# One attention stage of a decoder kernel: scores in four row groups of 32 rows, heads attended one by one, and a new order of its units

**Profiler page.** The page is one execution under the profiler, slowest core; times in us unless marked ns, Lnnn a source line. Parts: engine busy times, 40 slices in busy tenths (PEclk is TensorE's granted clock), DMA queues, the critical chain, the costliest instruction groups (busy, mean ns, idle before and its releaser), DMA issues. The chain is left out here.

```text
span 1042.1 us, 15443 instructions
## 1 busy us (share of the span) xinstructions
PE 866.7 (83%) x5568; PEld 666.6 (64%) x5568; DVE 569.6 (55%) x1421; ACT 448.8 (43%) x877; POOL 268.4 (26%) x239
## 2 busy tenths in 40 slices
PE   4996997799987997889986998979985647799865
PEld 3874885747775786736774886736673435557753
DVE  3547463468727574358826674357823333378425
ACT  2322322277634422358744422357742202387522
POOL 3003002155422101246503101245601102165201
PEclk9966987989997997989998997989996957899977
DMA  8200000000000000000000000000000000000000
GB/s 302 98 1 11 1 1 10 11 2 1 2 1 1 14 1 11 11 1 2 1 2 0 12 1 11 1 0 2 1 1 0 11 0 1 1 1 2 1 1 10
DMA packets 11561, 14.01 MB, mean 13 GB/s; under 512 B 1365, under 2 KB 10330, under 8 KB 11098
## 3 DMA queue, kind: packets, MB, share of 16 engines
q1 hardware_dynamic: 11482, 12.99, 3.6%
HBM read 11.94 MB, written 1.05 MB: 12 GB/s over the span
## 5 line engine op out<-in xcount | busy, mean ns | idle before, releaser
L1525 POOL TENSOR_TENSOR rstd<-rstd,minus_half 128x2 f32<-128x2 f32 (+1 forms) x48 | 37.7, 788 | 269.5 <-DVE rstd L1692 269.5
L1275 POOL TENSOR_TENSOR even<-even 128x512 f32<-128x512 f32 x64 | 81.0, 1266 | 86.3 <-issue 78.2
L1173 ACT ACTIVATE even<-ps,D_nb 128x128 f32<-128x128 f32 (+1 forms) x256 | 86.6, 421 | 21.0 <-DVE D_nb L1233 16.0
L1160 ACT ACTIVATE D_sw<-ps 32x512 f32<-32x512 f32 x128 | 75.3, 588 | 17.8 <-PE ps L1047 10.7
L1047 PE MATMUL ps<-even,D_w_sb 128*128 128x512 f32 x128 | 77.2, 695 | 3.6 <-ACT even L1152 3.5
L501 PE MATMUL ps<-odd 96*128 96x33 f32 x512 | 67.5, 289 | 6.7 <-DVE x L576 6.7
L501 PEld LDWEIGHTS ps<-odd 96*128 96x128 f32 x512 | 66.1, 208 | 9.8 <-DVE x L576 5.5
L458 PE MATMUL ps<-A_kT,even 128*128 128x96 f32 x512 | 70.1, 294 | 0.0
L458 PEld LDWEIGHTS ps<-A_kT,even 128*128 128x128 f32 x512 | 67.7, 210 | 3.2 <-issue 3.2
L1180 ACT ACTIVATE even<-ps 128x768 f32<-128x768 f32 x64 | 51.9, 812 | 37.3 <-PE ps L1073 36.6
L1073 PEld LDWEIGHTS ps<-pack_A_sb,even 128*128 128x128 f32 x384 | 42.6, 143 | 38.4 <-issue 33.5
(11 more groups left out here) (258 smaller groups left out, 1883.4 us busy)
## 6 DMA issues: line engine op xcount, KB each, us to landing
C_wi_sb<-in_C_wi SPq DMA_DIRECT2D x1, 2048.0 KB, 7.8
C_wo_sb<-in_C_wo SPq DMA_DIRECT2D x1, 2048.0 KB, 12.2
x<-in_x SPq DMA_DIRECT2D x5, 256.0 KB, 2.9
ctx<-in_ctx SPq DMA_DIRECT2D x4, 256.0 KB, 2.9
D_w_sb<-in_D_w SPq DMA_DIRECT2D x1, 1024.0 KB, 13.6
out<-ysum SPq DMA_DIRECT2D x4, 256.0 KB, 2.3
even<-in_F_w SPq DMA_DIRECT2D x2, 256.0 KB, 3.1
D_wv_sb<-in_D_wv SPq DMA_DIRECT2D x1, 512.0 KB, 14.4
```

Source lines behind the costliest of these rows:

```text
L1160: ins = act.activation(D_sw[dst, kind, :], ps[src, proj_bank(n), :], ACT.Copy, scale=-1.0)
L1173: ins = act.activation(D_p[:, u % 2, hh, keys], ps[:, 2 + 2 * (u % 2) + hh, keys], ACT.Exp, bias=D_nb[:, u % 2, t, hh:hh + 1])
L1275: pool.tensor_tensor(D_qk[:, hp % 2, kind, :], D_t[:, kind, 0, :], D_t[:, kind, 1, :], ALU.add)\
```

**Starting point.**

| | before |
|---|---|
| time, median of 3 runs (lowest, highest) | 1043.63 us (1042.65, 1046.34) |
| profiled execution: its time, its span | 1043.93 us, 1042.1 us |
| PE busy | 866.7 us (83%) |
| PE weight loads | 666.6 us (64%) |
| DVE busy | 569.6 us (55%) |
| ACT busy | 448.8 us (43%) |
| POOL busy | 268.4 us (26%) |
| mean granted TensorE clock | 0.887 |

**Computes.**

```python
q = (hidden_states @ Wq.T + bq) * (1.0 / np.sqrt(d))      # d = 8, h = 16
k = hidden_states @ Wk.T + bk
v = hidden_states @ Wv.T + bv
cq = q.reshape(b, nc, w, h, d)                             # w = 32
ck3 = _chunk3(k.reshape(b, nc, w, h, d))                   # chunk before, own, next
scores = jnp.einsum('bcxhd,bcyhde->bcxhey', cq, ck3).reshape(b, s, h, 3 * w)
...                                                        # -inf outside, at the first and last chunk
probs = jax.nn.softmax(scores, axis=-1)
attn = jnp.einsum('bcwhpd,bcdhep->bcwhe', cp, cv3)
```

**Modification.** The masked query copies are 4 rather than 16, with the rows of 128 channels split into four groups of 32: a score matmul of one group contracts over its 32 rows. The four groups write to four banks, and both chunks of a unit share the bank of a group, so that a unit's scores use banks 0 to 3 and not two of four; the scores of a unit wait for the softmax subtraction of the unit before. All copies are made on ACT. Attend is one matmul for each head and chunk with 32 query columns, 8 value channels and a column of ones, and writes the 32 queries' rows directly; fold_heads and the mask of own heads fall away. The loop of a unit has the order scores of u+2, attend u, turn u+1, instead of turn u, fold of u-1, scores of u+2, attend u; ACT and DVE follow it.

```diff
-    c["qscale"] = (ch[:, None] // HD == np.arange(HEADS)) * (1.0 / np.sqrt(HD))
+    c["qscale"] = (ch[:, None] % 32 // HD == np.arange(4)) * (1.0 / np.sqrt(HD))
...
-        A_v = odd([WIN, ROWS * SEQ // CHUNK, GROUPS, 33])
-        A_p = odd([128, 2, CPU, GROUPS, WIN])
+        A_v = odd([WIN, ROWS * SEQ // CHUNK, HEADS, HD + 1])
+        A_p = odd([128, 2, GROUPS, CPU, WIN])
...
-        A_q = even([128, TOK // CHUNK, HEADS, CHUNK])
+        A_q = even([128, TOK // CHUNK, 4, CHUNK])
...
         def start_A_scalar_heads(act, p):
-            for h in range(HEADS // 2):
-                ins = act.activation(A_q[:, 0:8, h, :], A_qr[:, 0:SEQ].rearrange("p (c q) -> p c q", q=CHUNK), ACT.Copy,
+            for h in range(4):
+                ins = act.activation(A_q[:, :, h, :], A_qr[:].rearrange("p (c q) -> p c q", q=CHUNK), ACT.Copy,
                                      scale=qscale[:, h:h + 1])
...
         def stages_AB_scalar(act, q, p, pieces):
             if q is not None:
                 exps(0)
+                turn_copy(0)
                 exps(1)
             for u in range(A_UNITS):
-                if q is not None:
-                    ...                                     # copies of unit u
                 for i in range(3):
-                    if i == 2 and q is not None and u + 2 < A_UNITS:
-                        exps(u + 2)
                     if pieces[3 * u + i]:
                         pieces[3 * u + i]()
+                    if i == 1 and q is not None:
+                        if u + 1 < A_UNITS:
+                            turn_copy(u + 1)
+                        if u + 2 < A_UNITS:
+                            exps(u + 2)
...
         def A_scores(pe, p, u):
-            pe.wait_ge(*A_sub(p, max(u - 1, 0)))
-            for c in range(CPU):
-                ...
-                bank = 2 * (u % 2) + c
-                for g in range(GROUPS):
-                    mm = pe.matmul(ps[:, bank, WIN * g:WIN * g + WIN],
-                                   A_q[:, CPU * u + c, 4 * g:4 * g + 4, :].rearrange("p h q -> p (h q)"),
-                                   A_kT[:, r, CHUNK * cc:CHUNK * cc + WIN], start=side is None,
-                                   stop=side is None or g == GROUPS - 1)
+            pe.wait_ge(*A_sub(p, u))
+            ...                                             # edge masks: four of 96 columns for an edge chunk
+            for c, r, cc in chunks:
+                for g in range(GROUPS):
+                    group = slice(32 * g, 32 * g + 32)
+                    mm = pe.matmul(ps[:, g, WIN * c:WIN * c + WIN],
+                                   A_q[group, CPU * u + c].rearrange("p h q -> p (h q)"),
+                                   A_kT[group, r, CHUNK * cc:CHUNK * cc + WIN], start=not edges, stop=True,
+                                   skip_group_check=True)
...
-        def fold_heads(pe, q, u):
-            ...
             def attend(u):
-                pe.wait_ge(*A_y_sb(q, u))
+                pe.wait_ge(*A_o_sb(q, max(u - 1, 0)))
                 for c in range(CPU):
                     pe.wait_ge(*A_pT_sb(q, CPU * u + c + 1))
-                    for g in range(GROUPS):
-                        col = 33 * (GROUPS * c + g)
-                        mm = pe.matmul(ps[:, 6, col:col + 33], A_pT[:, u % 2, c, g, :], A_v[:, CPU * u + c, g, :],
-                                       start=True, stop=True)
+                for h in range(HEADS):
+                    g, j = divmod(h, 4)
+                    for c in range(CPU):
+                        to = 64 * (u % 2) + 32 * c
+                        mm = pe.matmul(ps[to:to + 32, 6, (HD + 1) * h:(HD + 1) * h + HD + 1],
+                                       A_pT[:, u % 2, c, g, 32 * j:32 * j + 32], A_v[:, CPU * u + c, h, :],
+                                       start=True, stop=True, tile_position=(0, to))
...
+            if q is not None:
+                A_scores(pe, q, 1)
+                turn(0)
             for u in range(A_UNITS):
-                turn(u); piece 3u; fold_heads(u - 1); A_scores(u + 2); piece 3u + 1; attend(u); piece 3u + 2
+                A_scores(u + 2); piece 3u; attend(u); piece 3u + 1; turn(u + 1); piece 3u + 2
...
-        def start_A_gpsimd(pool, p): ...                    # queries by head of the second row
-        def start_A_vector_heads(dve, p): ...               # 8 of 16 heads of the first row
-        def residual_A(dve, q, u): ...
-            def own_heads(u): ...
+            def normalise_A(u):
+                dve.wait_ge(*A_o_ps(q, u + 1))
+                half = slice(64 * (u % 2), 64 * (u % 2) + 64)
+                o = ps[half, 6, 0:HEADS * (HD + 1)].rearrange("p (h k) -> p h k", k=HD + 1)
+                link(dve.reciprocal(A_rs[half, :], o[:, :, HD]))
+                dve.tensor_tensor(A_o[half, :].rearrange("p (h d) -> p h d", d=HD), o[:, :, 0:HD],
+                                  A_rs[half, :].unsqueeze(2).to_broadcast([64, HEADS, HD]), ALU.mult)\
+                   .then_inc(A_o_sb.sem, 1)
+                dve.wait_ge(*A_o_sb(q, u + 1))
+                dve.tensor_tensor(x0[half, u // 2, :], A_o[half, :], x0[half, u // 2, :], ALU.add).then_inc(A_y_sb.sem, 1)
```

More of the change, by code:

```diff
@@ L60, in shape_constants @@
     ch = np.arange(128)
-    c["qscale"] = (ch[:, None] // HD == np.arange(HEADS)) * (1.0 / np.sqrt(HD))
-    c["own"] = np.arange(128)[:, None] // CHUNK == np.arange(4)
-    c["fold"] = np.arange(128)[:, None] % CHUNK == np.arange(CHUNK)
+    c["qscale"] = (ch[:, None] % 32 // HD == np.arange(4)) * (1.0 / np.sqrt(HD))
     q = np.arange(128) % CHUNK
@@ L158, in packed @@
             return whole, views
-        pack_A, (ident, A_wq, A_wk, A_wv, A_bq, A_bk, qscale, own, fold) = packed("pack_A", 9)
+        pack_A, (ident, A_wq, A_wk, A_wv, A_bq, A_bk, qscale) = packed("pack_A", 7)
         even.restart(A_Q_WORDS)
@@ L316, in decoder @@
         A_q_sb = signal("A_q_sb", 1)
-        A_q_act, A_q_dve, A_q_pool = signal("A_q_act", 1), signal("A_q_dve", 1), signal("A_q_pool", 2)
+        A_heads_ok = signal("A_heads_ok", 1)
         A_k_sb, A_v_sb = signal("A_k_sb", 1), signal("A_v_sb", 4)
@@ L324, in decoder @@
         A_o_ps, A_o_sb = signal("A_o_ps", A_UNITS), signal("A_o_sb", A_UNITS)
-        A_y_ps, A_y_sb = signal("A_y_ps", A_UNITS), signal("A_y_sb", A_UNITS)
+        A_y_sb = signal("A_y_sb", A_UNITS)
         x1_ok = signal("x1_ok", ROWS)
@@ L396, in start_A_scalar_heads @@
             act.wait_ge(*A_q_sb(p, 1))
-            for h in range(HEADS // 2):
-                ins = act.activation(A_q[:, 0:8, h, :], A_qr[:, 0:SEQ].rearrange("p (c q) -> p c q", q=CHUNK), ACT.Copy,
+            for h in range(4):
+                ins = act.activation(A_q[:, :, h, :], A_qr[:].rearrange("p (c q) -> p c q", q=CHUNK), ACT.Copy,
                                      scale=qscale[:, h:h + 1])
-            ins.then_inc(A_q_act.sem, 1)
+            ins.then_inc(A_heads_ok.sem, 1)
         def stages_AB_scalar(act, q, p, pieces):
@@ L407, in exps, with turn_copy @@
                 act.activation(A_p[:, u % 2], A_p[:, u % 2], ACT.Exp).then_inc(A_exp.sem, 1)
+            def turn_copy(u):
+                act.wait_ge(*A_o_ps(q, max(u - 1, 0)))
+                for c in range(CPU):
+                    act.wait_ge(*A_pT_ps(q, CPU * u + c + 1))
+                    act.activation(A_pT[:, u % 2, c].rearrange("p g k -> p (g k)"), ps[0:WIN, 4 + c, :], ACT.Copy)\
+                        .then_inc(A_pT_sb.sem, 1)
             if q is not None:
                 exps(0)
+                turn_copy(0)
                 exps(1)
             for u in range(A_UNITS):
-                if q is not None:
-                    act.wait_ge(*A_o_ps(q, max(u - 1, 0)))
-                    for c in range(CPU):
-                        act.wait_ge(*A_pT_ps(q, CPU * u + c + 1))
-                        act.activation(A_pT[:, u % 2, c].rearrange("p g k -> p (g k)"), ps[0:WIN, 4 + c, :], ACT.Copy)\
-                            .then_inc(A_pT_sb.sem, 1)
                 for i in range(3):
-                    if i == 2 and q is not None and u + 2 < A_UNITS:
-                        exps(u + 2)
                     if pieces[3 * u + i]:
                         pieces[3 * u + i]()
+                    if i == 1 and q is not None:
[3 more added lines that the diff above has]
+                            exps(u + 2)
         def start_A_tensor_qk(pe, p, x=x0, come=None):
@@ L447, in A_scores @@
         def A_scores(pe, p, u):
-            pe.wait_ge(*A_sub(p, max(u - 1, 0)))
-            for c in range(CPU):
-                r, cc = chunk_of(u, c)
-                bank = 2 * (u % 2) + c
[L453 to L456, removed]
-                for g in range(GROUPS):
-                    mm = pe.matmul(ps[:, bank, WIN * g:WIN * g + WIN],
-                                   A_q[:, CPU * u + c, 4 * g:4 * g + 4, :].rearrange("p h q -> p (h q)"),
```

(92 more changed lines are left out.)

7 lines of the change are left out of this document (1 added, 6 removed).

**Effect.** Run time went down by 3.6%.

| | before | after |
|---|---|---|
| time, median of 4 runs (lowest, highest) | 1044.99 us (1042.65, 1048.42) | 1007.91 us (1003.67, 1012.43) |
| profiled execution: its time, its span | 1043.93 us, 1042.1 us | 1007.38 us, 1005.6 us |
| PE busy | 866.7 us | 815.6 us |
| mean granted TensorE clock | 0.887 | 0.857 |
| time at the low clock (1.2 of 2.4 GHz) | 236 us | 287 us |

The kernel takes 0.9643 of the time of before (95% interval 0.9592 to 0.9695), 3.6% less. The granted clock has two levels, so a mean of 0.857 over 1005.6 us is 2 x (1 - 0.857) x 1005.6, or 287 us, at the low one. The four executions after the change spread over 9 us, and so do the clocks: 1003.67 us at 0.859, 1012.43 us at 0.850.

A forecast was written before the change was run, and what follows sets the result against it. TensorE was taken to set the pace in A, alone and beside B, at 5.28 us a unit of pair 0. From 1044.99 us, -42 (units) - 14 (starts) + 0 to 8 gave about 990 us, 8 times in 10 between 965 and 1022.

The forecast's parts named there:

- the attention alone: Units of A without B beside it: each was to gain 1.2 us at full clock, more at half clock.
- the start of pair 1: Start of A for pair 1: 5 us gained, as first scores no longer wait 3.13 us for DVE's queries by head.
- the units beside B and their starts: A beside B: 1.2 us gained a unit at full clock, plus 2 us for each of two starts within F.
- Scores in four row groups cost 0.5 us a unit at the full clock: Scores of a unit of A: from about 1.75 us to 0.5 us, 1.2 less, if four groups halve the load pace again.
- The step from loads in two row groups 0.05 us apart to four at half of that: Weight loads for scores: D's two alternating groups ran 0.05 us apart; four groups were assumed to halve that again.
- Attend stays at 1.7 us: Attend in a unit of A: 64 instructions instead of 16, 27 ns each for 32 weight columns, about 1.7 us.
- The slow side case: Attend at 0.07 us an instruction, 4.5 us a unit: +38 over 32 units, less 14, about 1067 us; slower by over 0.3%: 0.07.
- ScalarE's copies: ACT's copies directly before attend in a unit of A were to hold it some 0.4 to 0.5 us.
- Each of 32 units gains 1.2 us, more at the low clock: All 32 units of A: net 1.2 us each at full clock, more at half clock, about 42 us in all.
- The new order gives back 0 to 8 us, and less work may lower the granted clock: Loss against the gains: 0 to 8 us in the sum; less PE work may lower the granted clock, without its own figure.
- The single set of score banks gives back some microseconds: In the order of the B pieces, whose own chain now ends some waits: some microseconds given back.
- The starts of the attention for pairs 0 and 1 gain 5 us each: Starts of A: first scores and softmax wait less, 5 us for each of pairs 0 and 1, within 14 us for all starts.

**Why the prediction was right, and where it overstated the gain.**

The forecast was 990 us with a range of 965 to 1022; the kernel takes 1007.9 us. The gain was 37 us (3.6%) where 54 were forecast.

In what follows A is the first attention, B the cross attention beside which most of it runs, E the second cross attention and F the feed-forward layer; pairs 0 to 3 are the pairs of rows, and A of one pair has 8 units.

The main cause of the gain is cheaper TensorE work where the first attention runs alone: there, and at the start of the attention for pair 1, 29 of the 37 us were gained (21.5 and 7.8). Another 8 us came from GpSimd, which no longer works during E (18.9 to 14.8 us, twice). The 24 units that run beside B saved 50 us of TensorE work, with their starts in F, and gained nothing in all. Scores went from 1.92 to 0.70 us a unit and attend from 1.90 to 1.19 us, a fold of 0.41 us fell away, and TensorE's busy time counted at the full clock fell from 775 to 703 us. That the shapes of scores and attend carry the gain is shown by undoing them: with attend alone put back to its old shape the kernel took 0.9994 of the time of before, with the scores alone put back to 128 rows 0.9742, with both 0.9881, against 0.9643 for the whole change. The new shape of attend carries most of it, 1.4% beside old scores and 3.5% beside new ones. What is left of the gain with both old shapes, 1.2%, belongs to the other parts: no fold, no queries by head on VectorE and GpSimd, the new order.

That the time fell into the range is in part luck. Three terms were too small, by 6 us (the attention alone), 3 us (the start of pair 1) and 8 us (GpSimd, which was not in the sum), and they covered half of the one that was far too large: some 35 us were forecast for the units beside B and their starts, and none came.

Point by point:

- **Scores in four row groups cost 0.5 us a unit at the full clock.** Right: 0.43 us of pace and the latency of the last. The step from loads in two row groups 0.05 us apart to four at half of that was borne out, with 29 ns. The Trainium skill ("TensorE: Matmul & The Clock Gate", Part 3, Packing small matmuls) states that matmuls in distinct row groups overlap, and gives 3.07 times for four groups of long matmuls; this trace agrees that they overlap, with 29 ns an instruction against 0.11 us before, 3.8 times.
- **Attend stays at 1.7 us, paced by loading weight columns at 27 ns an instruction.** Too cautious: it ran at 16 ns an instruction, 1.2 us a unit. The slow side case, 0.07 us an instruction, did not come. ScalarE's copies were to hold attend by 0.4 to 0.5 us; they held it by 0.25 us in the unit read.
- **Each of 32 units gains 1.2 us, more at the low clock.** This step failed, in both directions. Where the attention runs alone (8 units), a unit went from 5.3 to 3.1 us and the stretch lost 21.5 us, with the start of pair 0 in it. Beside the cross attention (24 units) about 29 us were forecast, with 4 more for the two starts in F. The three stretches gave 3.9, 3.4 and 0.8 us, and of the last two, 4.1 us each belong to E; F and the attention beside B took 0.7 and 3.3 us longer than before.
- **The new order gives back 0 to 8 us, and less work may lower the granted clock, at no price of its own.** This is the term that was mis-sized: the two took 36 us. The work saved was itself larger than forecast, 72 us where scores and fold were to save 1.6 us in each of 32 units, 51 us, so the gain fell short only by what was given back. The clock took 21 us: 287 us at the low clock instead of 236, nearly all of the increase in those three stretches (22.7, 36.6 and 36.3 us against 10.2, 23.9 and 13.7). Longer waits took 15 us. The forecast saw a lower clock only as a small consequence of less work. But it is the kind of work that counted: with all scores put back to 128 rows, by the same number of instructions, TensorE had 42 us more work and 202 to 276 us at the low clock instead of 283 to 303; in the profiled execution, the fastest of four, the first stretch of attention beside cross attention took 46.1 instead of 52.9 us. Beside the old attend the same step took the low-clock time from 328 or more to 260 us or less, and the kernel from 0.9994 to 0.9881.
- **The single set of score banks gives back some microseconds.** Right in kind, but named at the wrong place. The largest waits, up to 4.6 us, come at the entrance of the stretch, where the softmax of unit 1 had moved behind the last normalisation of F. With that softmax put back in front of it the kernel took 0.952 of the time of before.
- **The starts of the attention for pairs 0 and 1 gain 5 us each.** In pair 0 the first scores came 4.4 us sooner after the first matmul of the stage (12.4 instead of 16.8 us). The start of pair 1 gave 7.8 us; the first scores waited 1.05 instead of 3.13 us, and one unit of scores instead of two stood before the softmax.
- **Not in the forecast:** GpSimd no longer makes queries by head, and E of pairs 0 and 1 each got 4.1 us shorter. With products of the same size put back on GpSimd, 3.4 us of each 4.1 came back, and the kernel took 0.971 of the time of before instead of 0.9643.

What stays open: how much work on all rows keeps the clock up (two extra matmuls of 128 rows a unit did not, and the kernel took 0.973), what else about the scores of 32 rows than their rows might count, and why A of pair 0 had 16 us at the low clock in one profile of this order and 41 in another.

**What to carry to other kernels.**

Count a saving on TensorE at the clock that will be granted after it, not at the one before: here 72 us of work saved became 37, and of two shapes for the same scores the one that keeps four times the rows busy, with more work, gave a stretch of 46.1 instead of 52.9 us beside other work, and cost the whole kernel some 10 us where its 42 us of added work would have cost four times that. Where a gain is expected in several places, look at each: the kernel got faster where its attention runs alone, and no faster where it shares the engines. When parts of a change touch the same engine's clock, time them in combination: the same row groups stood at 1.1% slower beside the old attend and 1.0% faster beside the new one. When an operation is moved across a stage boundary to simplify a loop, look at what stands before it in its new engine's order: one softmax of 2 us behind a normalisation made TensorE wait 4.6 us.

**What the runs showed of the hardware that was not expected.**

- Small matmuls issued much faster than their count suggests: 64 instructions of 96x32 weights and 9 columns took 1.19 us, 16 ns each in the mean, with alternating column tiles, against 0.11 us for 128 weight columns. Read one by one in the trace they start in pairs, about 3 ns apart within a pair and 31 ns from pair to pair. The score instructions in four row groups start in fours, 7 ns apart, and once under way each four follows 0.11 us behind the last; the weight loads of 64 rows in stage D, before the change, started in twos, 7 ns apart, every 0.11 us.
- A busier TensorE can have the lower clock. With row-group scores and old attends it was busy for 88% of A of pair 0 at a mean clock of 0.60; before, for 84% (58.1 of 69.5 us) at 0.87. In the former the low clock lasted 61 us on end, most of them in this stretch, with TensorE busy for 94% of them. The Trainium skill ("TensorE: Matmul & The Clock Gate", Part 1, What's actually happening) says that the gate follows how busy the engine has been recently. Busy time as the profile counts it did not order the clocks here.
- A DVE operation of 128x4 elements that reads and writes SBUF lasted 2.91 us before the change and 2.89 us in the kernel with GpSimd's copies back, until a GpSimd product of 128x2048 ended; without it, 0.17 us. The Trainium skill ("SBUF — State Buffer", SBUF: two separate sides) describes an exclusive lock on a port pair that the two engines share, under which the later one is blocked for the whole instruction; these numbers agree with it, and the reductions from PSUM beside it were not stretched.
